# Reading the first 32 expert tiles early, and block ends without a drain, in a gated two-branch transformer stack

## The diff under test

For L0f alone (`ready=READY`, 32 tiles), VectorE works out in L0x, once sequence 11 has been ranked, how many full tiles each expert has already, and a table of the first 32 full tiles. The three new pieces are `ready_counts` (12 chained operations), `ready_rows` (8) and `ready_table` (two TensorE transposes, one copy). The expert phase opens with these tiles: SyncE waits only for the sends of sequences 0 to 11, and for the late sends, the zero tiles and the table of the remaining 47 tiles ahead of tile 32. GpSimd's list is not touched: all 16 late sends stand ahead of the first scatter. The bookkeeping of the remaining tiles is spread over tiles 1 to 12, the turning and copying of the table stand at tile 14. The zero tiles come from SyncE, one behind each of the tile reads 6 to 21, and the weight loads of L2x behind read 22.

Every block is opened with `no_gpsimd_drain=True`, which leaves the engines to meet on semaphores. The fillers change: 10 ahead of the last `turn_out`, 7 ahead of the `rank` of sequences 13 to 15 and 3 in place of 8 at the end, in L0x and in L2x; 7 in `values` for n < 2 and 5 for n > 13 in L1x (there also a wait for `s_x`); in L0f 8 in place of 0 at the opening and none in place of 50 before tile 0; in L2f none in place of 2; 14 in place of 46 after the last tile of both.

```diff
     def block(self):
-        return self.work.enter_context(self.nc.Block())
+        return self.work.enter_context(self.nc.Block(no_gpsimd_drain=True))
...
             def turn_out(s):
+                if route is not None and s.n == NB - 1:
+                    spin(nc, c, psS[:, 3], 10)
...
+                if s.n >= NB - 3:
+                    spin(nc, c, psS[:, 3], 7)
                 pe.wait_ge(s_sel, q + 1)
...
+            def ready_table(s):
+                if s.n == LATE - 1:
+                    pe.wait_ge(s_list, READY_LIST)
+                    pe.wait_ge(s_exp, 4 * NB)
+                    for i in range(2):
+                        mm = nc.tensor.transpose(psS[0:1, 0, i * P:(i + 1) * P], r.list[:, 2 + i:3 + i], c.ident)
+                    mm.then_inc(s_listed, 1)
+
-            each_round([(scores, 0)] + [(logits, -4)] * (route is not None)
+            each_round([(ready_table, -7)] * ready + [(scores, 0)] + [(logits, -4)] * (route is not None)
...
             if route is not None:
-                spin(nc, c, psS[:, 0], 8)
+                spin(nc, c, psS[:, 3], 3)
...
-                       + [(soon(places), -5), (late(put_down), -4), (late(places), -4), (late(shares), -4)] * (route is not None),
+                       + [(soon(places), -5), (late(put_down), -4), (late(places), -4)] * (route is not None)
+                       + [(ready_rows, -6), (ready_table, -7)] * ready
+                       + [(late(shares), -4)] * (route is not None) + [(ready_counts, -5)] * ready,
...
             def values(s):
+                if s.n < 2:
+                    spin(nc, c, psO[:, 1], 7)
+                if s.n > NB - 3:
+                    pe.wait_ge(s_x, NB)
+                    spin(nc, c, psG, 5)
...
         def _(sp):
-            empty(sp, range(E if shared else E // 2))
-            for load in loads:
-                load(sp)
+            if not READ:
+                empty(sp, range(E))
+                for load in loads:
+                    load(sp)
...
-            for ring in r.s_sent:
-                sp.wait_ge(ring, 64 * (NB // RING))
-            sp.wait_ge(r.s_empty, 16 * (SPARE + E))
-            sp.wait_ge(s_table, 1)
+            for i, ring in enumerate(r.s_sent):
+                after(sp, ring, 64 * len([n for n in range(LATE if READ else 0) if n % RING == i]))
             for t in range(TILES):
+                if t == READ:
+                    for ring in r.s_sent:
+                        sp.wait_ge(ring, 64 * (NB // RING))
+                    sp.wait_ge(r.s_empty, 16 * (SPARE + E))
+                    sp.wait_ge(s_table, 1)
...
+                if READ and XR <= t < XR + E:
+                    empty(sp, [t - XR])
+                if READ and t == XR + E:
+                    for load in loads:
+                        load(sp)
...
-            spin(nc, c, psT[:, 1], 2 if shared else 0)
+            spin(nc, c, psT[:, 1], 0 if shared else 8)
...
-            if not shared:
-                table()
+            if not shared and not READ:
+                table(0)
...
-            if not shared:
-                spin(nc, c, psT[:, 1], 50)
             turn_in(0)
...
+                if READ and t == TABLE_AT:
+                    table(t % 2)
                 if t + 2 < TILES:
                     turn_in(t + 2)
-            spin(nc, c, psT[:, 0], 46)
+            spin(nc, c, psT[:, 0], 14)
...
             c.wait(act, weights)
-            if not shared:
-                empty(act, range(E // 2, E))
...
+            if READ:
+                owners(r.reached[:, :], 0, READ)
+            else:
+                tile_counts()
...
                 spotted(t)
+                if READ and t == 1:
+                    tile_counts()
+                if READ and t == 3:
+                    tiles_left()
+                if READ and t == 5:
+                    sums()
+                if READ and t == 7:
+                    experts()
+                if READ and t == 8:
+                    tile_rows()
+                if READ and t == 10:
+                    spare_rows()
+                if READ and t == 12:
+                    tile_owners()
...
-            r = Route(nc, first, ctx, "L0f", 1, 0, UNIT_GLU, False)
+            r = Route(nc, first, ctx, "L0f", 1, 0, UNIT_GLU, False, READY)
```

More of the change, by code:

```diff
@@ L333, in __init__ @@
         self.ends, self.table = sb("ends", [1, E], I32), sb("table", [1, 2 * P], I32)
+        if ready:
+            self.full, self.reached, self.other = (sb(n, [P, E]) for n in ("full", "reached", "other"))
+            self.list, self.ready_table = sb("list", [P, 4]), sb("ready_table", [1, 2 * P], I32)
         self.xT = sb("xT", [P, KC, (NB if keep else 2) * P])
@@ L466, in heads_attention @@
                 "hr rt ri lg lo pick sel rank put ex share")
+        ready = route is not None and r.ready > 0
+        if ready:
+            s_list, s_listed = ph.semaphores("list listed")
         if gathered is not None:
@@ new lines, in sums, with experts @@
+            def sums():
+                running_sum(v, link, tiles, run, run2)
+            def experts():
+                link(v.tensor_scalar(run[:, 0:E - 1], run2[:, 0:E - 1], part, None, ALU.is_le))
+                link(v.tensor_reduce(tab[:, 0:1], run[:, 0:E - 1], AXX, ALU.add), wait=False)
+                if READ:
+                    link(v.tensor_tensor(tiles[:, 0:E - 1], tiles[:, 0:E - 1], fewer[:, 0:E - 1], ALU.subtract))
+                link(v.tensor_tensor(run[:, 0:E - 1], run[:, 0:E - 1], tiles[:, 0:E - 1], ALU.mult))
+                link(v.tensor_reduce(tab[:, 1:2], run[:, 0:E - 1], AXX, ALU.add))
```

137 lines of the change are left out of this document (97 added, 40 removed).

## The program it belongs to

```python
x = x + tanh(g_xattn[0]) * attention16heads(layernorm(x), ctx, mask)   # phase L0x
x = x + tanh(g_ffn[0])   * moe_glu(layernorm(x))                       # L0f: 16 experts, top 4
x = x + tanh(g_xattn[1]) * single_head_attention_and_mlp(...)          # L1x
x = x + tanh(g_ffn[1])   * two_local_attention_layers(...)             # L1f
x = x + tanh(g_xattn[2]) * attention16heads(layernorm(x), ctx)         # L2x
x = x + tanh(g_ffn[2])   * (moe(layernorm(x)) + shared_expert(...))    # L2f: 16 experts, top 4
x = x + tanh(g_xattn[3]) * attention16heads(...)                       # L3x
x = x + tanh(g_ffn[3])   * fourier_filter(layernorm(x))                # L3f

def moe_glu(x):           # 2048 tokens of 256
    probs = softmax(x @ gate_w.T); w, idx = top_k(probs, 4); w = w / sum(w)
    return sum over the four experts e of w_e * ((silu(x @ w1[e]) * (x @ w3[e])) @ w2[e])
```

## Where the time went without the edit

| | |
|---|---|
| median of three runs | 1834.75 us |
| the profiled execution itself | 1839.33 us |
| its span, first to last instruction | 1837.5 us |
| mean granted TensorE clock | 0.979 |
| busy: TensorE matmuls / VectorE / ScalarE / GpSimd | 1710.9 / 1142.0 / 976.0 / 921.6 us |
| L0x block ends / L0f block ends / L2f block ends | 217.2 / 390.9 / 1617.7 us |

### One profiled run, no edit

How to read it: one execution, slowest core, us unless ns; L and a number is a source line. 1 busy time by engine, 2 the same in 40 slices (tenths; PEclk the granted TensorE clock), 3 DMA queues, 4 the chain that set the end, 5 groups by cost and what they waited for, 6 DMA issues and landing times. The chain is left out here.

```text
span 1837.5 us, 38625 instructions
## 1 busy us (share of the span) xinstructions
PE 1710.9 (93%) x12050; PEld 1324.9 (72%) x12094; DVE 1142.0 (62%) x3372; ACT 976.0 (53%) x2775; POOL 921.6 (50%) x1096
## 2 busy tenths in 40 slices
PE   7999589989889999999999999999978999989997
PEld 4787368858646777777777777768857888847775
DVE  4787636627746666766676666457874453327775
ACT  3777235524425656665665666457851455427761
POOL 2366645534445565565556555234774344466610
PEclk9999699999999999999999999999998999999999
DMA  4233355555120000000000000022434344332101
GB/s 158 83 113 104 132 165 172 173 172 188 50 102 1 2 1 1 1 2 1 1 1 1 1 1 1 1 79 90 154 117 171 102 125 131 105 129 91 42 7 47
DMA packets 74550, 138.48 MB, mean 75 GB/s; under 512 B 11568, under 2 KB 56880, under 8 KB 71920
## 3 DMA queue, kind: packets, MB, share of 16 engines
q1 hardware_dynamic: 59472, 95.22, 16.3%
q0 software_dynamic: 13728, 39.60, 6.4%
q10 hardware_dynamic: 1152, 1.18, 0.2%
HBM read 85.14 MB, written 50.82 MB: 74 GB/s over the span
## 5 line engine op out<-in xcount | busy, mean ns | idle before, releaser
L1320 POOL TENSOR_TENSOR L1f_rn<-L1f_ss,L1f_root_c 128x8 f32<-128x8 f32 x64 | 105.9, 1655 | 201.5 <-DVE L1f_ss L1626 200.0
L1453 PE MATMUL L1f_psQ<-L1f_xT,arena 128*128 128x128 f32 x1408 | 167.7, 275 | 0.9 <-ACT L1f_xT L1534 0.9
L1453 PEld LDWEIGHTS L1f_psQ<-L1f_xT,arena 128*128 128x128 f32 x1408 | 164.8, 192 | 2.8 <-ACT L1f_xT L1534 1.1
L1927 POOL DMA_INDIRECT outs_L2f<-L2f_tiles_ys,L2f_tiles_spot x79 | 75.6, 957 | 122.8 <-ACT L2f_tiles_ys L2070 122.8
L1335 POOL TENSOR_TENSOR L1f_rot<-L1f_qn,L1f_sinT 128x512 f32<-128x512 f32 x64 | 113.2, 1790 | 28.8 <-DVE L1f_qn L1642 28.8
L1552 ACT ACTIVATE L1f_sg<-L1f_psQ,vec1f 128x128 f32<-128x128 f32 x192 | 63.4, 364 | 118.7 <-PE L1f_psQ L1453 117.9
L1380 PE MATMUL L1f_psQ<-arena,L1f_hT 128*128 128x512 f32 x256 | 118.4, 605 | 0.6 <-ACT L1f_hT L1541 0.6
L1672 DVE SCALAR_TENSOR_TENSOR L1f_hid<-L1f_psQ,vec1f,L1f_sg 128x128 f32<-128x128 f32 x192 | 61.4, 346 | 78.2 <-ACT L1f_sg L1552 77.1
L1927 POOL DMA_INDIRECT outs_L0f<-L0f_tiles_ys,L0f_tiles_spot x79 | 76.0, 962 | 65.5 <-ACT L0f_tiles_ys L2070 64.9
L1465 PE MATMUL L1f_psB<-arena,L1f_hid 128*128 128x256 f32 (+1 forms) x384 | 99.7, 388 | 0.0
L1325 POOL TENSOR_TENSOR L1f_pr<-L1f_pr,L1f_rs 128x512 f32<-128x512 f32 x64 | 95.7, 1515 | 6.8 <-DVE L1f_rs L1636 6.8
(11 more groups left out here) (512 smaller groups left out, 4700.4 us busy)
## 6 DMA issues: line engine op xcount, KB each, us to landing
L0f_tiles_xs<-rows_L0f SPq DMA_DIRECT2D x79, 144.0 KB, 2.3
L2f_tiles_xs<-rows_L2f SPq DMA_DIRECT2D x79, 144.0 KB, 2.2
arena<-in_w_L2f SPq DMA_DIRECT2D x8, 1120.0 KB
arena<-in_w_L1f SPq DMA_DIRECT2D x8, 1088.0 KB, 7.6
L1x_got<-outs_L0f SPq DMA_DIRECT2D x16, 512.0 KB, 3.7
L3x_got<-outs_L2f SPq DMA_DIRECT2D x16, 512.0 KB, 3.5
arena<-in_w_L0f SPq DMA_DIRECT2D x8, 768.0 KB, 4.9
rows_L2f<-zero SPq DMA_DIRECT2D x31, 144.0 KB
```

The source lines that it names most:

```text
L1320: nc.gpsimd.tensor_tensor(rn[:, s.p, h], ss[:, s.p, h], root_c[:, 0:LH], ALU.pow).then_inc(s_rn, 1)
L1453: mm = nc.tensor.matmul(out, w, xT[:, k], start=(k == 0), stop=(k == KC - 1), skip_group_check=True)
L1927: nc.gpsimd.indirect_dma_start(r.outs, bass.IndirectOffsetOnAxis(spot[:, t % YR:t % YR + 1], 0), ys[:, t % YR], None).then_inc(r.s_out[t % ...
```

## Measured

Faster: a run takes 1.1% less time than it did.

The changed kernel takes 1816.11 us, the median of four runs (1814.02 to 1816.26), against 1835.59 for the kernel before beside it (1834.42 to 1838.25): a ratio of 0.9889, 95% interval 0.9872 to 0.9906. That is 19.5 us less. The forecast was 1805.2 us in a range from 1796 to 1815: the direction was right, the size was not, and the range missed by 1.1 us.

A forecast was written before the change was run, and what follows sets the result against it. TensorE, busy 93% of the span, was taken as the bound, with time to win only where it idles or spins. 9.8 + 7.8 + 7.9 + 2.7 + 1.3 = 29.5 us off 1839.33, less 4.6, gave 1805.2 us; range 1796 to 1815.

The forecast's parts named there:

- Step 1: End of L0x: list and fillers add 3.2 us to VectorE, GpSimd's drain goes; block end at 217.8 instead of 217.2.
- the fillers of rank, some 9: L0x, bound from above: the fillers at rank, some 9 us, among the additions if none is hidden.
- Step 2: L0f's tiles: turn of tile 5 at 243.3, 15.2 us won; after the losses 9.8 us at the last tile.
- the weight loads (1.1 MB) then crowd one or two landings: -0.7: L0f's tiles: SyncE's zero tiles leave no slack, and weight loads behind them delay landings; 0.7 us lost, between 0 and 4.
- the bookkeeping's -0.5: L0f's tiles: 5.8 us of VectorE bookkeeping, mostly covered by VectorE's waits; 0.5 us lost.
- Steps 3 and 4: Ends of L0f and L2f: GpSimd's drain is a fixed cost and goes; 7.8 and 7.9 us won.
- Rival B: Block ends: the drain's work stays on GpSimd, whose first instruction behind a block waits; 20.5 us won, 1814; chance 0.12.
- Step 5: L2x and L2f's opening: 1.5 us won at L2x's end, 1.2 at the opening; 2.7 us, between 0 and 5.
- Step 6: Other block ends, L1x, L1f and L3f: VectorE's 0.44 us drain goes at each; 1.3 us won. L1x's fillers 0.
- rival A: The forecast itself, including a flag that drops only GpSimd's drain: 24 to 34 us won, 1801 to 1811; chance 0.60.
- C: L0f's tiles give back more, by full bookkeeping, the port rule or L0x ending at 221: 1811; chance 0.13.
- D: The fillers pay: full clock through L1x's opening and end and both tails, L0x hidden better; 1798; chance 0.12.

## Review

### Why the prediction was wrong, by its own steps

**Step 1, L0x: 217.8 forecast, 219.5 measured.** The two halves were priced the wrong way round. VectorE's last drain starts 205.2 to 206.8 us into L0x in the four traces without the list, 206.1 and 207.3 with the list and no tail fillers, and 208.9 to 210.2 in the eleven with both. So the list costs some 1.0 (between -0.6 and 2.1) where 2.1 was said, and the fillers 2.8 (between 1.6 and 4.1), where the ten were given 1.6, the clock 0.5 back, and the seven nothing. The failed term is **"the fillers of rank, some 9"**, which stood in the bound above and was nothing in the sum. The earlier trace rows gave 0.22 us each at the full clock, but at the clock of this stretch seven took 2.65 us, and held back a rank whose operand had been ready for 1.6. The bounds named in that step also add up to more than 16 us, and the text kept block ends to 221 without a reason.

**Step 2, the tiles: 9.8 forecast, 6.0 measured.** The mechanism held: late sends, the first scatter at 240.81 (239.8), four buffers, a stop at tile 5, its turn at 243.89 (243.3), the clock at half behind it. The failed terms are **"the weight loads (1.1 MB) then crowd one or two landings: -0.7"**, which measured 2.5 in the turns of TensorE, and **the bookkeeping's -0.5**, which measured 1.9: VectorE's idle time in a tile covers it only where no scatter is awaited as well. The table was 1.0 and its next turn came 1.4 late. The clock was put at 3.2 and measured 2.2 here, and less in two traces of the same kind. With the 0.5 right behind the stop, for which the sum had no term, these make 8.5 where the sum had 5.4. The split rests on single traces, of which two with the same instructions differ by up to 1.7 in tiles 5 to 17, so that the clock's part above all is rough; the loads' 2.5 and the table's 1.4 come back in almost every trace. The bound "from above 4" for the loads was right and was kept out of the sum.

**Steps 3 and 4, the drains: 7.8 and 7.9 forecast; both hold, with the fillers gone too.** From the last turn to the block's end L0f now takes 5.3 us instead of 13.2, so 7.9. L2f is 8.5 shorter, of which 7.9 are this. GpSimd's first work in L1x starts at 377.43, 0.4 us behind the block's end; the 11.9 and 7.8 us were no work that someone else had to wait for. Rival B is out. What the step rightly said in half a sentence, that the fillers must go too, mattered as much: the flag without it gave 4.9 of the 16.

**Step 5, L2x: 1.5 forecast, 0.6 measured** (191.1 to 190.6, in rounded lengths). Without the tail fillers L2x is 189.1 and 189.3 long, and 190.2 to 191.8 in the eleven traces with them: they cost some 1.3 here, where 0.8 was said. The opening of L2f gave 0.6 of 1.2, but L2f is between 221.5 and 223.2 long in the traces of the changed kernel and its variants, so that these 0.6 are not apart from nothing.

**Step 6, 1.3 forecast, 0 measured.** The text had put into rival A that the flag drops only GpSimd's drain and still counted the 1.3. The 444 ns at the end of L1x are in both traces. The fillers of L1x were put at 0; that phase is 0.8 shorter in this trace. It is 122.7 and 123.2 with the flag and no new fillers there, and 121.0 to 122.9 with them (122.4 in the mean), so they may have won some 0.5.

**The last subtraction.** The sum was made against an execution of 1839.33 and moved down by 4.6 to a median of three. In five later sets the median of the kernel before was 1834.96 to 1836.68, so about 3 us of that execution were its own. A profiled draw and the median of another kernel differ by as much again in either direction: the kernel with early loads was profiled at 1809.36 with a median of 1814.11.

**The rivals.** C, at 1811, named most of the right places: a late L0x and bookkeeping that costs more. B's 1814 lies nearer by number alone, since nothing of its mechanism is there. D said that the fillers pay; the kernel without them in the tails is 5.1 us faster.

**The rule on the shared port pair** (the Trainium skill, "SBUF — State Buffer", the part on the shared port pair) was cited for sends that stretch beside VectorE. The prediction left out two conditions of that page: an operation with two SBUF inputs contends only with a GpSimd operation that reads SBUF, and whichever of the two starts first holds the pair. The traces agree with the order. A send or scatter that begins inside one of the long two-input operations of the tile table takes longer by what is left of that operation, less 0.12 to 0.13 us; that holds 61 times in the seventeen traces, and the four others began within 0.02 us of the operation's start and were not held. In the kernel before, the send at 222.06 had 1.26 us left and took 1.14 more than the usual 0.96. In the kernel without tail fillers 0.59 were left, and the scatter took 0.46 more:

```profile
255.96 0.93 DVE L2176 TENSOR_TENSOR L0f_tiles_reach<-L0f_tiles_run,consts 128x752 f32<-128x752 f32 x1
```

```profile
256.30 1.42 POOL L2013 DMA_INDIRECT outs_L0f<-L0f_tiles_ys,L0f_tiles_spot  x1 [0.67 <-DVE L0f_tiles_spot L2279]
```

A send that begins first keeps its length, as in the kernel with eight buffers and early bookkeeping:

```profile
238.61 0.88 DVE L2182 TENSOR_TENSOR L0f_tiles_one<-L0f_tiles_reach 128x705 f32<-128x705 f32 x1
```

```profile
238.45 0.96 POOL L358 DMA_INDIRECT rows_L0f<-hr_L0f,place_L0f  x1 [0.30 <-issue]
```

An operation that reads one input from PSUM holds nothing up: a send at 1392.30 of the changed kernel, with 0.65 us of such an operation left, took 0.96, and so did the 35 others like it. So the price is at most half a microsecond for a scatter beside the bookkeeping in these traces. All sixteen sends at the opening of the changed kernel took 0.96, where two took 2.10 and 1.26 before; the 0.5 for interference in step 2 wasn't needed.

### What to carry to other kernels

An early start is worth what the next buffer behind it allows: 32 tiles begun 20 us earlier brought 5.3 us in their two phases while four output buffers waited behind sixteen sends, and 14.5 with eight. Count the buffers between a queue that is busy and the engine that is to run ahead, before moving work forward. When two things end a phase together, such as a drain and a row of fillers, price both and remove both. In a loop that runs through DMA landings, a block of loads of a megabyte cost one to three microseconds at each of the places tried, so give it a term in the sum. Count idle time as cover only when nothing else is late. And fillers ahead of a matmul whose operand is about to come cost what they overrun.

### What was not expected of the hardware

GpSimd's drain took 7812 ns in two phases and was nothing but its own length. The other engines' drains at the end of L0f took 0.1 to 3.7 us in the changed kernel; TensorE's, 3662 ns, ran from 372.8 to 376.5 and was among the last to finish there.

A stop of TensorE doesn't always cost it its clock. At 272 to 276 it had 2.20 us of matmuls and kept 1.00; with 0.77 us in the same window it fell to 0.57 in the next, and after the 6.5 us at tile 5 to 0.50. In the two kernels with the loads behind read 22 whose first stall was made shorter or filled, the stall at the loads became dearer (tiles 17 to 31 in 28.9 and 27.9 us against 25.4); in the one with eight buffers, where the first was gone, it did not (25.2).

A GpSimd send that began inside a VectorE operation with both inputs in SBUF took longer by what was left of that operation, less 0.13 us (1.42 instead of 0.96 with 0.59 left). One that began first kept its 0.96, and so did those beside an operation that reads PSUM.
